# Four-head attention on one core: GpSimd adds probability tiles in threes, and six rounds of ones replace nine

### What is the reference?

```python
# n = 4096 positions, 4 heads of 32 channels
q, k, v = ...                                   # (b, 4, 32, n)
scores = jnp.einsum('bhdn,bhdm->bhnm', q, k) * scale
attn = jax.nn.softmax(scores, axis=-1)
out = jnp.einsum('bhnm,bhdm->bhdn', attn, v)
```

### Which lines change?

GpSimd adds tiles 3t and 3t+1 into a sum buffer, and then tile 3t+2 into the same buffer: 20 additions in a unit instead of 14. Five rounds of ones take two such sums each, in steps 8, 14, 20, 26 and 31; one more takes tiles 30 and 31 directly, in step 31. ScalarE's waits and the read-out of the totals follow the new counts.

```diff
-L0_SUMS, L1_SUMS = 30, 14
+L0_SUMS, L1_SUMS, L1_ROUNDS = 30, 20, 5
...
+                def triples(ub, r):
+                    pe.wait_ge(L1.p_summed, ub * L1_SUMS + (4 * r + 6))
+                    if r == 0:
+                        pe.wait_ge(L1.z_free, ub + 1)
+                    two = halves(PSUMS[2 * r % 3]) + halves(PSUMS[(2 * r + 1) % 3])
+                    over_keys(7, [ONES[:, 0:32]] * 4, two, r == 0, r == L1_ROUNDS - 1).then_inc(L1.sum_used, 1)
+
                 def sums(ub, s):
                     if s % 2 == 1:
...
-                        if j >= L1_SUMS:
-                            last = over_keys(7, [ONES[:, 0:32]] * 4, two, False, j == STEPS // 2 - 1)
+                        if s == STEPS - 1:
+                            last = over_keys(7, [ONES[:, 0:32]] * 4, two, False, False)
                         last.then_inc(L1.p_used, 1)
-                    elif s >= 6 and s % 4 == 2:
-                        r = (s - 6) // 4
-                        pe.wait_ge(L1.p_summed, ub * L1_SUMS + (2 * r + 2))
-                        if r == 0:
-                            pe.wait_ge(L1.z_free, ub + 1)
-                        two = halves(PSUMS[2 * r % 3]) + halves(PSUMS[(2 * r + 1) % 3])
-                        over_keys(7, [ONES[:, 0:32]] * 4, two, r == 0, False).then_inc(L1.sum_used, 1)
+                        if s == STEPS - 1:
+                            triples(ub, L1_ROUNDS - 1)
+                    elif s >= 8 and s % 6 == 2:
+                        triples(ub, (s - 8) // 6)
...
                         act.wait_ge(L1.p_used, u * (STEPS // 2) + (j + 1))
-                        if j >= 2:
-                            act.wait_ge(L1.p_summed, u * L1_SUMS + (j - 1))
+                    if s >= 4:
+                        act.wait_ge(L1.p_summed, u * L1_SUMS + (2 * ((s - 4) // 3) + (s - 4) % 3 // 2 + 3))
+                    elif s < 2:
+                        act.wait_ge(L1.p_summed, u * L1_SUMS + (s + 1))
...
+                act.wait_ge(L1.sum_used, u * L1_ROUNDS + (L1_ROUNDS + 1))
...
-                            for j in range(L1_SUMS):
-                                pool.wait_ge(L1.p_ready, u * STEPS + (2 * j + 4))
-                                if j == 0:
-                                    pool.wait_ge(L1.sum_used, u * (L1_SUMS // 2) + 1)
-                                if j >= 3:
-                                    pool.wait_ge(L1.sum_used, u * (L1_SUMS // 2) + ((j - 3) // 2 + 2))
+                            for t in range(2 * L1_ROUNDS):
+                                pool.wait_ge(L1.p_ready, u * STEPS + (3 * t + 4))
+                                if t == 0:
+                                    pool.wait_ge(L1.sum_used, u * L1_ROUNDS + 1)
+                                if t >= 3:
+                                    pool.wait_ge(L1.sum_used, u * L1_ROUNDS + ((t - 3) // 2 + 2))
                                 pool.sem_inc(wait_passed, 1)
-                                nc.gpsimd.tensor_tensor(PSUMS[j % 3], P[2 * j % 4], P[(2 * j + 1) % 4],
+                                nc.gpsimd.tensor_tensor(PSUMS[t % 3], P[3 * t % 4], P[(3 * t + 1) % 4],
+                                                        ALU.add).then_inc(L1.p_summed, 1)
+                                pool.wait_ge(L1.p_ready, u * STEPS + (3 * t + 5))
+                                pool.wait_ge(L1.p_summed, u * L1_SUMS + (2 * t + 3))
+                                pool.sem_inc(wait_passed, 1)
+                                nc.gpsimd.tensor_tensor(PSUMS[t % 3], PSUMS[t % 3], P[(3 * t + 2) % 4],
                                                         ALU.add).then_inc(L1.p_summed, 1)
```

More of the change, by code:

```diff
@@ L1042, in _ @@
             pool.sem_inc(L0.p_summed, 3)
+            pool.sem_inc(L1.p_summed, 2)
             pool.wait_ge(loaded, 32)
```

### What does the profiler show before the change?

How to read it: one execution, slowest core, us unless ns; L and a number is a source line. 1 busy time by engine, 2 the same in 40 slices (tenths; PEclk the granted TensorE clock), 3 DMA queues, 4 the chain that set the end, 5 groups by cost and what they waited for, 6 DMA issues and landing times.

```text
span 10490.7 us, 127544 instructions
## 1 busy us (share of the span) xinstructions
PE 7660.2 (73%) x34952; PEld 2283.3 (22%) x34952; DVE 6926.3 (66%) x12076; ACT 4943.6 (47%) x6300; POOL 3407.5 (32%) x1547
## 2 busy tenths in 40 slices
PE   8889995337888999533698899953369889995336
PEld 2222221003222222100322222210032222221003
DVE  5367775886536777588653677758855367775885
ACT  3335554663333555476233355547623335555762
POOL 5635551000463555100046355510005635551000
PEclk9989998658998999865899899976689989997668
DMA  0010000000001000000000000000000000000000
GB/s 23 1 25 1 1 1 1 0 1 8 9 1 25 1 1 1 1 0 1 8 9 3 22 1 1 1 0 0 1 10 7 7 19 1 1 1 0 0 1 8
DMA packets 20441, 53.14 MB, mean 5 GB/s; under 512 B 6304, under 2 KB 6304, under 8 KB 18592
## 3 DMA queue, kind: packets, MB, share of 16 engines
q1 hardware_dynamic: 10656, 33.21, 1.0%
q10 hardware_dynamic: 9216, 12.60, 0.5%
HBM read 12.23 MB, written 8.39 MB: 2 GB/s over the span
## 4 chain that ended last, share of the span: by engine, by line
PE 53%; DVE 18%; issue 14%; ACT 7%; POOL 3%; DVEq 2%; ACTq 2%; DMA 0%; POOLq 0%; SPq 0%; PEldq 0%
PE PS L359 18%; PE PS L380 9%; DVE SM L1128 6%; PE PS L388 6%; POOL ARENA L1060 3%; ACT ARENA L796 2%; PE PS L341 2%; ACT XIN L934 2%; PE PS L351 2%; PE PS L352 1%; PE PS L449 1%; DVE XIN L1397 1%; PE PS L771 1%; PE PS L342 1%; DVE ARENA L1404 1%
## 5 line engine op out<-in xcount | busy, mean ns | idle before, releaser
L1128 DVE TENSOR_REDUCE SM<-PS 128x1 f32<-128x512 f32 x5120 | 3294.4, 685 | 1474.5 <-PE PS L380 894.1
L796 ACT ACTIVATE ARENA<-PS 128x1024 f32<-128x1024 f32 x2560 | 2609.3, 1023 | 3042.2 <-PE PS L388 1898.9
L1084 POOL TENSOR_TENSOR ARENA<-ARENA 128x1024 f32<-128x1024 f32 x896 | 2112.3, 2357 | 2284.4 <-ACT ARENA L796 1823.6
L380 PE MATMUL PS<-ARENA 96*128 96x512 f16 x4096 | 1599.9, 401 | 233.2 <-DVE SM L1128 135.8
L359 PE MATMUL PS<-ARENA 128*32 128x512 f32 (+1 forms) x10240 | 1653.8, 611 | 149.4 <-ACT ARENA L796 140.1
L934 ACT ACTIVATE XIN<-ARENA 128x1024 f16<-128x1024 f32 x1056 | 1197.2, 1136 | 480.8 <-DVE ARENA L1409 404.2
L1060 POOL TENSOR_TENSOR ARENA<-ARENA 128x1024 f32<-128x1024 f32 x480 | 1129.1, 2352 | 853.9 <-ACT ARENA L796 831.0
L388 PE MATMUL PS<-ARENA 98*128 98x512 f16 x4096 | 1231.6, 382 | 8.4 <-ACT ARENA L796 4.9
L1095 POOL MEMSET ARENA<- 128x1156 f32 x12 | 12.3, 1064 | 2591.7 <-DVEq L286 2591.7
L380 PEld LDWEIGHTS PS<-ARENA 96*128 96x128 f16 x4096 | 376.3, 97 | 2055.7 <-DVE SM L1128 1893.6
L359 PE MATMUL PS<-ARENA,SM 128*32 128x512 f32 (+1 forms) x4736 | 645.3, 603 | 18.3 <-POOL ARENA L1060 18.3
(11 more groups left out here) (266 smaller groups left out, 7805.2 us busy)
## 6 DMA issues: line engine op xcount, KB each, us to landing
ARENA<-XIN SPq DMA_DIRECT2D x192, 64.0 KB, 2.1
ARENA<-XIN ACTq DMA_DIRECT2D x192, 64.0 KB, 2.1
XIN<-x_dram SPq DMA_DIRECT2D x4, 2048.0 KB, 7.4
out_dram<-X SPq DMA_DIRECT2D x4, 2048.0 KB, 8.5
W<-weights_dram SPq DMA_DIRECT2D x1, 2211.5 KB, 8.5
K<-consts_dram SPq DMA_DIRECT2D x1, 1536.0 KB, 11.7
```

The costliest lines, as they stand in the source:

```text
L380: return mm(PS[:, t % 2, :], QS[h][0:96, bass.ds(col + r * BLK, BLK)], KS[h][0:96, chunk(m)], start=True, stop=True)
L796: go(P[s % 4].rearrange("p (i n) -> p i n", i=2), PS[:, 2 + 2 * (s % 2):4 + 2 * (s % 2), :], ACT.Exp, scale=scale).then_inc(L.p_ready, 1)
L1084: nc.gpsimd.tensor_tensor(PSUMS[j % 3], P[2 * j % 4], P[(2 * j + 1) % 4], ALU.add).then_inc(L1.p_summed, 1)
L1128: v.tensor_reduce(MX[:, t // 8, t % 8:t % 8 + 1], PS[:, t % banks, :], AX.X, ALU.max).then_inc(L.tile_free, 1)
```

### What were the times without the change?

| what | before |
|---|---|
| median of 3 runs | 10492.82 us |
| the profiled execution's own time | 10492.5 us |
| its span in the profile | 10490.7 us |
| TensorE busy (PE) | 7660.2 us, 73% |
| VectorE busy (DVE) | 6926.3 us, 66% |
| ScalarE busy (ACT) | 4943.6 us, 47% |
| GpSimd busy (POOL) | 3407.5 us, 32% |
| from 900 to 1200 us, inside the attention: PE, DVE, ACT, POOL | 279.00, 218.44, 156.26, 155.55 us |

### Faster or slower?

Slower: a run takes 18.7% more time than it did.

The changed kernel takes 12455.06 us (median of 4 runs, 12448.96 to 12465.16), the kernel before 10492.85 us: a ratio of 1.1872, 95% interval 1.1853 to 1.189. The forecast was 10515 us with a range up to 10580. Most of the loss lies in another layer than the one that was changed.

What follows compares the result with a forecast made beforehand. TensorE was taken to set the attention's pace, VectorE close behind. Terms of -30 us (60 units with a follower), +24 (waits for GpSimd) and +28 (last units) made +22, so 10515 us, range 10455 to 10580.

Steps and rivals of the forecast that it cites:

- TensorE sets the pace in the attention: Attention stage, 900 to 1200 us: TensorE busy 279.00 of 300, VectorE close behind at 218.44.
- Two dropped rounds in steps 0 to 28: Steps 0 to 28 of a unit: each dropped round worth at most 0.80 us, counted as 1.0 us for two.
- exponentials that wait for GpSimd: Steady state of a unit: GpSimd's 20 additions leave little slack, costing 0.4 us a unit, +24 us in all.
- At the end of a unit one round goes and one comes: Unit's end: step 29's round goes, -0.5 us; step 31 has three rounds instead of two, +1.0 us.
- GpSimd was to set the pace in the last unit of a batch: Last unit of each batch: three steps take 4.1 us, three tiles' additions 4.7; about +7 us, +28 for four batches.

### Why was the prediction wrong?

**The main cause is a branch in a later layer that the data decides, and the prediction did not have it.** The changed additions give the softmax totals other last bits. These go through the rest of the layer into the third one, whose quick search for the 512th largest score then fails in some row in 3 of 16 places where it failed in none, and each time VectorE runs an exact bisection of 416 passes with the other engines waiting. One takes 615.4 us in the trace, the three 1844 of the 1958 us lost. With the branch out of reach the changed kernel takes 10614.4 us, 1.2% over the kernel before. That it is the rounding and not the work is shown by runs that only name two operands of a sum in the other order: the kernel before then enters the bisection once and takes 11107.8 us, the changed kernel never does and takes 10611.9. Neither the count of three nor that there is any entry is a property of adding in threes.

**The prediction summed terms of the attention stage alone, and left the rest of the kernel at nothing without a reason.** This is the step that failed. That TensorE sets the pace in the attention fits its 279.00 busy us of 300; but it was taken for granted that a change in rounding moves no time elsewhere. The kernel's source has a conditional with 416 passes, and a line that stands in the source and has no row in the profile is a cost that the measured data happened not to meet. It belonged among the ways in which the time ends elsewhere, at 530 us and more a time: 416 passes at the 1276 ns that a pass of the same kind and size takes in the page before.

**Two dropped rounds in steps 0 to 28 were to give 1.0 us a unit, of which 0.4 goes to exponentials that wait for GpSimd.** Right in kind and too small: the steps ahead of a unit's end became 1.3 us shorter in units without divisions and 1.6 in those with them, with GpSimd's waits in it; the two were not measured apart.

**At the end of a unit one round goes and one comes, for a net +0.5 us.** Mis-sized: the end takes 11.75 us instead of 9.08, 2.67 us more, and another 1.4 to 2.6 us (in one place 4.2) in the 29 of 60 places where TensorE's clock falls. The extra round in step 31 is there, but the larger part was not seen: GpSimd now still adds when VectorE makes the next unit's shift, and the two-tensor subtraction of 128x8 elements takes 2.25 us instead of 0.17. Written as eight one-column subtractions, with a scalar as the second operand, it takes 1.06 us, and the kernel, its bisection still out of reach, takes 10514.3 instead of 10614.4 us. The Trainium skill's page "SBUF — State Buffer", section "Who interferes with whom", says that a VectorE instruction with two SBUF inputs contends with a GpSimd instruction that reads SBUF, and that one with at most one SBUF input does not, as long as it is outside the 2-port perf modes; by that rule the two-tensor form would wait for the addition's end, and a form with one input could run beside it. The traces agree: the one ends within 0.05 us of the addition (1008.48 and 1008.45), the other runs at 0.20 us each beside it. One input alone is not enough: the 128x8 cast ahead of the subtraction has a single input and also ends 0.03 us after the addition that it meets, at 0.27 to 0.32 us instead of 0.17. In which mode the cast runs, the traces do not show.

**GpSimd was to set the pace in the last unit of a batch, at a loss of 7 us.** Right in kind, over-sized: the last unit lost 4.4 us in three batches and 5.8 in the fourth, with GpSimd at 4.85 us a triple and hardly a gap.

Even without the bisection the forecast of 10515 us would have missed: 10612 to 10614 us lies above its range, and the term for the unit's end is why: in 56 units the ends cost 206 us more, where +0.5 each would be 28. That the one-column form ends at 10514 us, near the forecast, is chance, as it is another kernel.

### What carries over to other kernels?

Before a change of the order or grouping of a sum is costed, look for branches, searches or loop counts downstream that the data decides; fix the branch in both kernels to read the change's own price, and look for a branch first when the time jumps by a whole number of equal pieces. Such a jump says nothing for or against the change: another order of the same operands can remove it or bring it, and a time measured on one set of data holds for that set. When work is moved onto GpSimd, look at what VectorE does at the moments at which all other engines wait for it, at instructions with two SBUF inputs first: here a subtraction of 8 columns cost 2.25 us instead of 0.17.

### What did the runs show of the hardware?

A VectorE subtraction of 8 columns with two SBUF inputs was held up for the whole rest of a 2.35 us addition on GpSimd (2.25 instead of 0.17 us), while eight subtractions with a per-partition scalar from SBUF beside the same addition took 0.20 us each. GpSimd's second, dependent addition began 0.18 us after the first had ended. TensorE, idle for 2.16 to 2.18 us, kept its 2.4 GHz in one unit (16 matmuls in 1.91 us) and fell to a mean grant of 0.54 in another (3.38 us). The second unit makes divisions, the first does not: of the 29 places with the fall, 28 are in units with divisions. Why is not shown.
